# Reordering the attention stage of an adaLN transformer block with a mixture of experts

**Profile.** The page is one execution under the profiler, slowest core; times in us unless marked ns, Lnnn a source line. Parts: engine busy times, 40 slices in busy tenths (PEclk is TensorE's granted clock), DMA queues, the critical chain, the costliest instruction groups (busy, mean ns, idle before and its releaser), DMA issues.

```text
span 370.6 us, 6223 instructions
## 1 busy us (share of the span) xinstructions
PE 332.7 (90%) x1598; PEld 255.3 (69%) x1598; DVE 311.7 (84%) x871; ACT 215.4 (58%) x452; POOL 223.1 (60%) x226
## 2 busy tenths in 40 slices
PE   3767888788749999999999999999999999999992
PEld 3546766667637657777777777777777777777661
DVE  3656579998888479999999999999999999999664
ACT  1244567876666766565656566565656566565451
POOL 3123235665446466776868686877768686877450
PEclk9968999999996999999999999999999999999999
DMA  6620000000001179565749393847658393936024
GB/s 167 171 97 2 0 1 3 14 18 15 17 14 31 35 172 215 111 141 108 157 93 203 58 215 85 180 108 140 145 104 179 69 225 64 203 88 142 0 86 142
DMA packets 24453, 37.24 MB, mean 100 GB/s; under 512 B 9952, under 2 KB 20336, under 8 KB 20976
## 3 DMA queue, kind: packets, MB, share of 16 engines
q1 hardware_dynamic: 24432, 37.00, 45.2%
HBM read 33.82 MB, written 3.17 MB: 100 GB/s over the span
## 4 chain that ended last, share of the span: by engine, by line
POOL 36%; issue 23%; PE 17%; ACT 11%; DVE 5%; SPq 3%; DMA 3%; POOLq 1%; ACTq 0%; DVEq 0%
POOL weighted L470 28%; ACT xn L508 3%; POOL wd_lo L480 2%; ACT probs L535 2%; POOL gu_lo L478 2%; DVE hidden L1029 2%; ACT hid_hi L586 2%; PE bank L739 2%; PE bank L781 2%; SPq L288 2%; POOL gu_lo L476 1%; PE bank L668 1%; DMA ga_all<-ga_dram 1%; PE bank L761 1%; PE bank L748 1%
## 5 line engine op out<-in xcount | busy, mean ns | idle before, releaser
L470 POOL TENSOR_TENSOR weighted<-silu,comb_b 128x512 f32<-128x512 f32 x104 | 135.4, 1302 | 58.8 <-ACT silu L571 58.7
L571 ACT ACTIVATE silu<-bank 128x512 f32<-128x512 f32 x112 | 67.1, 599 | 46.3 <-PE bank L763 45.9
L761 PE MATMUL bank<-h_hi,gu_lo 128*128 128x512 f32 x224 | 93.6, 418 | 0.3 <-issue 0.3
L1034 DVE TENSOR_TENSOR hid_lo<-hidden,hid_hi 128x512 fp32r<-128x512 f32 x98 | 81.4, 831 | 11.1 <-ACT hid_hi L586 3.2
L762 PE MATMUL bank<-h_lo,gu_hi 128*128 128x512 f32 x224 | 88.9, 397 | 0.0
L763 PE MATMUL bank<-h_hi,gu_hi 128*128 128x512 f32 x224 | 88.9, 397 | 0.0
L586 ACT CAST hid_hi<-hidden 128x512 fp32r<-128x512 f32 x98 | 61.0, 623 | 46.1 <-DVE hidden L1029 45.7
L1029 DVE TENSOR_TENSOR hidden<-bank,weighted 128x512 f32<-128x512 f32 x104 | 70.6, 679 | 6.9 <-POOL weighted L470 6.7
L1041 DVE TENSOR_TENSOR acc<-bank,acc 128x512 f32<-128x512 f32 x106 | 71.5, 676 | 0.1
L761 PEld LDWEIGHTS bank<-h_hi,gu_lo 128*128 128x128 f32 x224 | 42.2, 189 | 24.2 <-DVE hidden L1029 12.7
L763 PEld LDWEIGHTS bank<-h_hi,gu_hi 128*128 128x128 f32 x224 | 42.4, 189 | 10.3
(11 more groups left out here) (165 smaller groups left out, 491.6 us busy)
## 6 DMA issues: line engine op xcount, KB each, us to landing
comb_b<-comb_dram SPq DMA_DIRECT2D x52, 512.0 KB, 6.8
x_all<-x SPq DMA_DIRECT2D x8, 256.0 KB, 5.5
out<-y SPq DMA_DIRECT2D x8, 256.0 KB, 2.3
gu_raw<-w_gu SPq DMA_DIRECT2D x28, 64.0 KB, 4.0
ga_all<-ga_dram SPq DMA_DIRECT2D x1, 1024.0 KB, 4.7
comb_dram<-combT SPq DMA_DIRECT2D x8, 128.0 KB, 2.3
wd_raw<-w_down SPq DMA_DIRECT2D x26, 32.0 KB, 3.1
wmod_sb<-wmod SPq DMA_DIRECT2D x1, 384.0 KB, 4.1
```

Source lines behind the costliest of these rows:

```text
L470: nc.gpsimd.tensor_tensor(weighted[c % 2][:], silu[c % 2][:], comb_b[u][:, chunk_cols(c)], ALU.mult).then_inc(weighted_done, 1)
L571: nc.scalar.activation(silu[c % 2][:], gate_ps[c % 2][:], ACT.Silu).then_inc(silu_done, 1)
L761: nc.tensor.matmul(dst[:], gu_lo[u][:, half, :], hi, start=True, stop=False)
L1034: v.tensor_tensor(hid_lo[c % 2][:], hidden[c % 2][:], hid_hi[c % 2][:], ALU.subtract).then_inc(low_done, 1)
```

**Timings so far.**

| What | Value |
|---|---|
| median of 3 runs | 368.28 us (367.57 to 369.85) |
| the profiled execution, its own time | 372.87 us |
| span of the profiled execution | 370.6 us |
| mean granted TensorE clock | 0.976 of full |
| DVE busy | 311.7 us (84%) |
| PE busy | 332.7 us (90%) |
| ACT busy | 215.4 us (58%) |
| POOL busy | 223.1 us (60%) |

**Task.**

```python
h = layernorm(x) * (1 + ca) + sa
x = x + ga * attention(h, Wq, Wk, Wv)      # one head, causal, softmax over 256 keys
h = layernorm(x) * (1 + cb) + sb
# router: sigmoid scores plus bias, best 4 of 8 groups, best 6 of 64 experts, weights normalised
# feed-forward: one shared expert pair and the 64 experts, each silu(h gT) * (h uT) dT, weighted
x = x + gb * moe(h)
```

**Change tried.** Only the order of calls changes, in all four engines' loops, and one wait of ScalarE's `probabilities` (from `x2_done` to `rsum_done`). On GpSimd and VectorE the loop starts at `i = -1` and ends at `i = NC_ + 1`. VectorE makes the first statistics and rows of chunk `i+2` in iteration `i` (before: `i+1`), the maxima of chunk `i` (before: `i-1`), and the routing steps of chunks `i-2` and `i-3` (before: `i-3` and `i-4`). ScalarE takes the second normalised rows ahead of the probabilities, makes hT of chunk `i+1` behind h2T, and tanh behind hT. TensorE transposes the first rows of chunk `i+1` beside the second rows of chunk `i-2`, and makes scores ahead of the attention output.

```diff
--- before.py
+++ after.py
@@ -445,18 +445,17 @@
                                         ALU.mult).then_inc(comb_done, 1)
 
             deviation(0, 0)
-            for i in range(NC_ + 2):
-                if i + 1 < NC_:
-                    deviation(0, i + 1)
-                if i >= 4:
-                    combine(i - 4)
-                if 1 <= i <= NC_:
-                    deviation(1, i - 1)
-                if i < NC_:
+            for i in range(-1, NC_ + 2):
+                if 0 <= i < NC_:
                     gate_values(i)
                 if i >= 2:
                     split_rows(i - 2)
-            combine(NC_ - 2)
+                if i >= 3:
+                    combine(i - 3)
+                if 1 <= i <= NC_:
+                    deviation(1, i - 1)
+                if i + 2 < NC_:
+                    deviation(0, i + 2)
             for c in range(NC_):
                 shared_hidden(c)
 
@@ -530,7 +529,7 @@
                 for q in range(BPC):
                     act_e.wait_ge(max_done, BPC * c + q + 1)
                     wait(act_e, pT_mm, BPC * (c - 1) + q + 1)
-                    wait(act_e, x2_done, c)
+                    wait(act_e, rsum_done, c)
                     for r, w in enumerate((slice(0, P), slice(P, SW))):
                         ins = nc.scalar.activation(probs[:, q, w], attn_ps[q][:, w], ACT.Exp,
                                                    bias=neg_max[:, 2 * q + r:2 * q + r + 1],
@@ -610,23 +609,25 @@
 
             act_e.wait_ge(qk_mm, 1)
             nc.scalar.activation(wqk[:], bank[3][:, 0:D], ACT.Copy, scale=float(D) ** -0.5).then_inc(wqk_ready, 1)
+            modulated_rows(0)
+            key_side(0)
             for i in range(NC_ + 2):
-                if i < NC_:
-                    modulated_rows(i)
+                if i >= 2:
+                    normalised(i - 2)
                 if 1 <= i <= NC_:
                     probabilities(i - 1)
                     values(i - 1)
                     transposed_probabilities(i - 1)
-                if i < NC_:
-                    key_side(i)
-                if i >= 2:
-                    normalised(i - 2)
                 if i >= 2:
                     expert_rows(i - 2)
+                if i + 1 < NC_:
+                    modulated_rows(i + 1)
                 if i >= 2:
                     router_tanh(i - 2)
                 if i >= 4:
                     comb_rows(i - 4)
+                if i + 1 < NC_:
+                    key_side(i + 1)
             for c in range(NC_):
                 if c in COMB_BEFORE:
                     comb_rows(COMB_BEFORE[c])
@@ -796,24 +797,28 @@
                                               ident[:])
                 ins.then_inc(yT_mm, 1)
 
+            first_rows(0)
+            key_side(0)
+            scores(0)
             for i in range(NC_ + 2):
-                if i < NC_:
-                    first_rows(i)
-                if 1 <= i <= NC_:
-                    values(i - 1)
-                if i < NC_:
-                    key_side(i)
                 if 1 <= i <= NC_:
                     transposed_probabilities(i - 1)
-                    attention_out(i - 1)
                 if i >= 2:
                     second_rows(i - 2)
-                if i < NC_:
+                if i + 1 < NC_:
+                    first_rows(i + 1)
+                if 1 <= i < NC_:
                     scores(i)
+                if 1 <= i <= NC_:
+                    attention_out(i - 1)
                 if i >= 2:
                     router(i - 2)
                 if i >= 4:
                     comb_rows(i - 4)
+                if i < NC_:
+                    values(i)
+                if i + 1 < NC_:
+                    key_side(i + 1)
 
 
 
@@ -1053,64 +1058,50 @@
                 v.tensor_tensor(y[c % 2][:].rearrange("p t d -> p (t d)"), t_ps[c % 2][:],
                                 x_all[:, tiles(c), :].rearrange("p t d -> p (t d)"), ALU.add).then_inc(y_done, 1)
 
-            for i in range(NC_ + 3):
-
-
-                a, b, r, d = i + 1, i - 1, i - 3, i - 4
-                has_a, has_b, has_r, has_d = (0 <= k < NC_ for k in (a, b, r, d))
-                if has_b:
-                    maxima(b, 0)
-                if has_d:
-                    route(d, 5)
-                if has_b:
-                    maxima(b, 1)
-                if has_d:
-                    route(d, 6)
-                if has_a:
-                    sum_stats(0, a)
-                if has_d:
-                    route(d, 7)
-                if has_a:
-                    mean_variance(0, a)
-                if has_d:
-                    route(d, 8)
-                if has_a:
-                    variance_eps(0, a)
-                if has_d:
-                    route(d, 9)
+            for i in range(-1, NC_ + 2):
+                m, a, b, r, d = i, i + 2, i - 1, i - 2, i - 3
+                has_m, has_a, has_b, has_r, has_d = (0 <= k < NC_ for k in (m, a, b, r, d))
                 if has_b:
                     sum_inverses(b)
                 if has_d:
+                    route(d, 5)
+                    route(d, 6)
+                if has_m:
+                    maxima(m, 0)
+                if has_d:
+                    route(d, 7)
+                if has_m:
+                    maxima(m, 1)
+                if has_d:
+                    route(d, 8)
+                    route(d, 9)
                     route(d, 10)
                 if i == 0:
                     dve.wait_ge(weights_in, 16 * 3)
                     v.tensor_scalar(bias_half[:], bias_sb[:], 0.5, None, ALU.add).then_inc(bias_ready, 1)
                 if i == 1:
-
                     v.memset(acc[:, FP32_STEPS * CT:], 0.0)
                     dve.wait_ge(shared_in, 16 * 4)
                     split_pair(wd_shared, 0, 0)
+                if has_b:
+                    residual(b)
+                if has_a:
+                    sum_stats(0, a)
+                if has_b:
+                    sum_stats(1, b)
+                if has_a:
+                    mean_variance(0, a)
+                if has_b:
+                    mean_variance(1, b)
+                if has_a:
+                    variance_eps(0, a)
+                if has_b:
+                    variance_eps(1, b)
                 if has_r:
-                    route(r, 0)
+                    for k in range(5):
+                        route(r, k)
                 if has_a:
                     normalised_rows(a)
-                if has_r:
-                    route(r, 1)
-                if has_b:
-                    residual(b)
-                if has_r:
-                    route(r, 2)
-                if has_b:
-                    sum_stats(1, b)
-                if has_r:
-                    route(r, 3)
-                if has_b:
-                    mean_variance(1, b)
-                    variance_eps(1, b)
-                if has_r:
-                    route(r, 4)
-
-
 
             c = NC_ - 1
             dve.wait_ge(combT_done, c)
```

**Predicted.** The prediction took a new circle of waits around each chunk as the bound: 13.8 us instead of 10.6, plus 22.6 us over seven periods, minus 2 for the drain, plus 20.6 in sum: 389 us, range 380 to 398.

**Outcome.** New time over old: 1.0951, so slower.

| Kernel | Time, us | Ratio to before | Span of the profiled execution, us | Granted clock |
|---|---|---|---|---|
| before | 369.06 median of 4 runs (367.57 to 372.03) | 1 | 370.6 | 0.976 |
| changed | 404.95 median of 4 runs (403.56 to 407.89) | 1.0951, 95% interval [1.0893, 1.1009] | 405.7 | 0.926 |

The account below looks back on a forecast made before the run.

Parts of the forecast that it names:

- The circle: Attention stage: a new circle of waits takes 13.8 us a chunk instead of 10.6, plus 22.6 us over seven periods.
- VectorE was nearly always busy before: Full part of the attention stage, kernel before: VectorE is nearly always busy, shown at 9 tenths.
- The price of the clock: Attention stage: TensorE, busy 8.9 of 13.8 us, may lose its clock; widens the range upward, no term in the sum.
- The drain: End of the attention stage: routing runs one iteration earlier, fewer steps wait at the end, minus 2 us.
- The reason given for the scores' place: TensorE's queue: scores (2.24 us) and both row transposes (about 0.5 us) stand ahead of attention out, lengthening the circle.
- The other side: Attention stage: circle overlaps more, VectorE stays limit at 10.4 us a chunk, drain gains 2 us: 365 us, chance 0.05.

**Why the prediction had the direction and missed the size.**

The main cause of the measured 35.9 us (369.06 to 404.95) is a circle of waits that the new orders close around each chunk. VectorE takes the next chunk's maxima ahead of this chunk's residual, and TensorE the next chunk's scores ahead of this chunk's attention output. ScalarE takes the second normalised rows, which need that residual, ahead of the next chunk's probabilities, and TensorE transposes those probabilities ahead of everything else. The circle is 13.4 us long at a granted clock of 0.97 and 15.2 us as it ran, with the clock at 0.80, against periods of 10.65 us before. Putting back the three orders together (ScalarE's normalised rows and gT copy, TensorE's attention output, VectorE's residual and second statistics ahead of the maxima) gave 373.7 us, 31.2 of the 35.9 us. VectorE's part also takes six routing steps in one block, and ScalarE's and VectorE's without TensorE's was not run, so it isn't shown that all three are needed. No single order explains the loss: ScalarE's normalised rows ahead of the probabilities, made alone in the kernel before, cost 4.1 us (374.9 against 370.8), and the gT copy put back alone in the changed kernel left 404.7 us.

**The circle: held.** The prediction was that a new circle from the transposed probabilities over residual, statistics, GpSimd's power, normalised rows and exponentials back to them would be 13.8 us long instead of 10.6, plus 22.6 us over seven periods. The trace of the changed kernel shows exactly this chain closed, with TensorE waiting 4.57 us for the probabilities. With TensorE kept busy by 14 unused matmuls (a filler) in that wait, so that its granted clock was 0.97 instead of 0.80, the seven periods took 94.1 us, 13.4 each: plus 20.1. In one of them the stretch from the transposed probabilities to the residual was 5.90 us, summed as 6.13 in the prediction, and from there to the normalised rows 5.00, summed as 5.01. Its premise that VectorE was nearly always busy before is too strong (52.7 of 62.5 us), and nothing hangs on it here. The Trainium skill, "PSUM — Partial Sum Buffer", section "Engine vs sequencer instructions", says that the queues of ScalarE, VectorE and GpSimd are strictly first in, first out. The trace agrees: with the attention output made early, a residual that could have run from about 96.9 us began at 101.76, behind the next chunk's maxima.

**The price of the clock: this step failed.** The prediction said that TensorE "may lose its clock for part of the stage", put it into the range and gave it no term in the sum. It was the largest missing term. Seven periods took 106.5 us, and 94.1 with the filler: 12.4 us. In the changed kernel a wait of 4.6 us for the probabilities is followed by matmuls at the lower level, 1.2 GHz: eight row transposes took 1.91 us there, and 1.04 us in the same period with the filler. From the transposed probabilities to the next maxima it was 4.78 against 3.37 us, and the rest of the two periods is equal within 0.02 us. The transposes and scores that run slowly are just the ones on the circle, so that stretch is paid in full. The Trainium skill, "TensorE: Matmul & The Clock Gate", section "Why this matters for your kernels", advises against idle gaps of TensorE between bursts of matmuls where throughput isn't to drop. The runs agree: filling the gap with useless work gained 7.5 us in all.

**The drain: failed.** The prediction took 2 us off for a drain with fewer routing steps. It became longer, 15.6 against 14.1 us from the last chunk's transposed probabilities to the first matmul of the shared-expert pass. The part that routing steps could shorten, from the last residual to its normalised rows, gave 0.4 us (4.34 instead of 4.71). The stretch from the transposed probabilities to that residual grew by 1.4 us, from 3.39 to 4.82: four row transposes now stand ahead of the attention output, and the matmuls there run at the lower level (mean clock of the drain 0.72, before 0.87). How much each of the two took no run isolated. With the three orders put back the drain took 16.6 us, behind seven periods that took 73.1 us together.

**The reason given for the scores' place: wrong in part.** The prediction put scores and row transposes on the circle because they stand ahead of attention out on TensorE. With attention out alone moved ahead of them the kernel became slower still, 418.6 us, since VectorE's maxima of the next chunk stand ahead of the residual whatever TensorE does. Either link alone is enough to put the scores there. With attention out alone moved, VectorE waited 32.5 us for scores over six periods; with VectorE's order alone changed, its residual waited 21.0 us for attention out, and the kernel took 397.8 us. With both it waited 0.5 us for scores, but the kernel still took 400.8 us: ScalarE still had the normalised rows ahead of the probabilities, and in four of six periods these rows waited for GpSimd. With ScalarE's calls put back alone the kernel took 391.6 us, with ScalarE's and attention out 384.6, and with all three 373.7. That the sum named only TensorE's link and yet came near the measured circle is partly luck: the last matmul of the attention output and VectorE's last step ahead of the residual ended within 0.01 us of each other (96.83 and 96.84 us).

**The other side** named was that VectorE stays the limit at 10.4 us a chunk. It did not stay so: its wait for scores grew from 0.5 to 21.2 us over six periods.

In sum: predicted plus 20.6 us. The clock in the stage adds 12.4, the drain 3.5 (plus 1.5 for minus 2), the start of the stage 1.1 (27.10 for 25.99 us; it lay anywhere from 23.7 to 27.1 us in the profiled runs, so the change may have no part in it), and the circle was 2.5 us too long (20.1 for 22.6): 20.6 + 12.4 + 3.5 + 1.1 - 2.5 = 35.1 us, the difference of the two spans. Not settled is what the last 4 to 5 us are that remain with the three orders put back. The periods there are as short as before, and the drain is 2.5 us longer, but the stage began 2.3 us earlier in its profiled execution, whose span of 369.8 us isn't longer than the 370.6 before; the loss stands in the medians alone (373.7 against 369.7 us).

**What to carry to other kernels.**

When calls in in-order engine loops are moved, don't count the work but walk the circle: start at one chunk's step, follow what waits for it over all engines until the next chunk's same step, and count everything that stands in front of each link in its own engine's queue, on every engine. A link is only opened when no engine on it still has the other chunk's work in front; of the two links that put the scores on the circle, opening VectorE's alone gained 7.1 us of 35.9, opening TensorE's alone cost 13.7, and opening both gained 4.2 while ScalarE's order stayed; with ScalarE's too it was 31.2. Where the new circle makes TensorE wait in each period (here 3.9 to 6.9 us), add a term for its slower clock, read from the same matmuls at the lower level: here it was more than half as large as the circle's own cost.

**What the runs showed of the hardware that was not expected.**

Fourteen matmuls of 128x128 that nobody reads, added to each of seven iterations, made the kernel faster, 397.5 against 404.95 us: TensorE's granted clock over six periods went from 0.80 to 0.97, and these periods from 90.8 to 80.5 us. The shared-expert pass of the changed kernel began after a drain with a clock of 0.72, and its first matmuls of 128x512 stood 0.43 us apart. At full clock they stood 0.23 us apart. This isn't a cost of the change: in the kernel before the first ones stood 0.43 us apart too, behind a drain with a clock of 0.87.
